# The update stage of a two-layer graph network: weights and first rows loaded earlier, products laid out for contiguous sums

**Profiler page.** One profiled execution on the slowest core, in us unless ns is written; L12 is line 12 of the kernel. 1 busy time (PEld: TensorE's weight loads), 2 busy tenths in 40 slices (PEclk: granted clock), 3 DMA queues, 4 the chain that ended last, 5 costly groups with the idle time before them and its releaser, 6 DMA issues. The chain is left out here.

```text
span 4535.9 us, 71046 instructions
## 1 busy us (share of the span) xinstructions
PE 3392.8 (75%) x16626; PEld 2225.0 (49%) x16626; DVE 2478.0 (55%) x5864; ACT 1773.5 (39%) x6538; POOL 3636.3 (80%) x2093
## 2 busy tenths in 40 slices
PE   7788777777777777777777777777765488888887
PEld 4566555555565565565655555555553122222222
DVE  4355444444444444444444444544443288888898
ACT  4133233223323322322332332232232377877786
POOL 1458888888888888888888888888887588888887
PEclk9888777777777777777777777778765699999998
DMA  7335554555555554555555555555555301111100
GB/s 207 100 80 103 92 96 87 93 94 89 94 94 93 92 94 87 92 95 96 89 91 94 89 97 91 91 93 95 91 89 80 67 24 41 31 39 31 36 27 13
DMA packets 679278, 371.36 MB, mean 82 GB/s; under 512 B 353555, under 2 KB 630342, under 8 KB 678631
## 3 DMA queue, kind: packets, MB, share of 16 engines
q0 software_dynamic: 421600, 138.91, 22.6%
q1 hardware_dynamic: 253732, 215.55, 19.7%
q10 hardware_dynamic: 3552, 12.34, 0.7%
HBM read 237.45 MB, written 126.35 MB: 80 GB/s over the span
## 5 line engine op out<-in xcount | busy, mean ns | idle before, releaser
L715 POOL DMA_INDIRECT sums<-msg_late,idx_now x850 | 1735.9, 2042 | 287.8 <-issue 232.7
L703 POOL DMA_INDIRECT gathered<-table,src_i x850 | 1075.3, 1265 | 406.2 <-issue 307.6
L1074 PEld LDWEIGHTS acc<-hot,msg 125*96 125x96 f32 (+1 forms) x6800 | 930.1, 213 | 558.7 <-issue 546.1
L1074 PE MATMUL acc<-hot,msg 125*96 125x64 f32 (+1 forms) x6800 | 932.6, 293 | 240.5 <-issue 165.6
L971 ACT ACTIVATE msg_late<-msg_ps 125x160 f32<-125x160 f32 x850 | 255.9, 301 | 1908.4 <-PE msg_ps L1100 1522.2
L768 DVE TENSOR_TENSOR msg<-w_ps,gathered 125x256 f32<-125x256 f32 x425 | 180.1, 424 | 1417.8 <-DMA gathered<-table,src_i 1131.1
L1353 ACT ACTIVATE y_terms<-ym,sums_in 125x64 f32<-125x64 f32 x3200 | 674.3, 397 | 147.1 <-PE ym L1428 146.0
L1100 PE MATMUL msg_ps<-window,turned_sb 80*125 80x160 f32 x1700 | 534.2, 404 | 94.0 <-ACT turned_sb L977 92.7
L1057 PE MATMUL w_ps<-fc,hid 128*125 128x448 f32 x850 | 554.4, 743 | 0.6 <-ACT hid L955 0.6
L1291 POOL TENSOR_TENSOR half<-terms 125x1024 f32<-125x1024 f32 x150 | 352.9, 2353 | 126.1 <-DVE terms L1492 111.8
L1093 PE MATMUL turned_ps<-same,hot_late 125*80 125x125 f32 x1700 | 405.0, 328 | 0.0
(11 more groups left out here) (187 smaller groups left out, 4544.3 us busy)
## 6 DMA issues: line engine op xcount, KB each, us to landing
src_rows<-in_src SPq DMA_DIRECT2D x170, 305.2 KB
window<-maps SPq DMA_DIRECT2D x850, 50.0 KB
maps<-maps SPq DMA_DIRECT2D x50, 390.6 KB
es<-in_edge_t SPq DMA_DIRECT2D x85, 187.5 KB
gathered<-table,src_i POOLq DMA_INDIRECT x850, 3.6
sums<-msg_late,idx_now POOLq DMA_INDIRECT x850
sums<-zeros ACTq DMA_DIRECT2D x24, 500.0 KB, 4.4
sums_in<-sums SPq DMA_DIRECT2D x36, 312.5 KB
```

Source lines behind the costliest of these rows:

```text
L703: pool.indirect_dma_start(gathered[:, n % BT, :], None, d["table0"][:, :], bass.IndirectOffsetOnAxis(ap=e["src_i"][:, n:n + 1], axis=0)) \
L715: pool.indirect_dma_start(d["sums1"][t % TABLES][:, :], bass.IndirectOffsetOnAxis(ap=e["idx_now"][:, g % 3, k:k + 1], axis=0), msg_late[:, ...
L1074: mm = pe.matmul(acc[0:m, c, :, ds(off, WIN)], msg[:, n % MSGS, col:col + m], hot[:, g % 2, k, 1:5, :], start=False, stop=(k == G - 1), sk ...
```

**Timings so far.**

| what | value |
|---|---|
| median of 3 runs | 4537.29 us |
| time of the profiled execution | 4537.64 us |
| span of the profiled execution | 4535.9 us |
| PE (matmul) busy | 3392.8 us, 75% |
| DVE (VectorE) busy | 2478.0 us, 55% |
| ACT (ScalarE) busy | 1773.5 us, 39% |
| POOL (GpSimd) busy | 3636.3 us, 80% |

**Task.**

```python
u0 = einsum('nu,nv,uvw->nw', xs, a0, Wu_ss) * INV64 + einsum('nui,nvi,uvw->nw', xv, a1, Wu_vv) * (INV_SQRT3 * INV32)
u1 = einsum('nu,nvi,uvw->nwi', xs, a1, Wu_sv) * INV_SQRT2048 + einsum('nui,nv,uvw->nwi', xv, a0, Wu_vs) * INV_SQRT2048
u0 = u0 + xs @ Lu_s * INV8
u1 = u1 + einsum('nui,uw->nwi', xv, Lu_v) * INV_SQRT32
return node_features + concatenate([u0, u1.reshape(n, 96)], axis=-1)
```

**Patch.**

- The update weights, the selector and the buffers of the update chunks are now allocated for the whole program. The weights are loaded, scaled and the selector made in the preparing stage, whose input buffer shrinks from 10 chunks to a ring of 7.
- The rows of the first update chunk except the sums are loaded by SyncE at the end of the edge pass, and waited for there.
- The first chunk's three tables are added on the vector engine and not on GpSimd. Its four turned matrices go to four PSUM banks and not through one.
- `y_terms` is written as `[w, v]` and not `[v, w]`, so that the sum over `v` reads contiguous elements; the scalar engine's 64 writes a block now have a stride of 64 elements.
- Of the three components of `terms`, the third is halved once and not twice, and its sum runs over 1024 and not 512 elements.
- Loads of node rows are cut into partitions 0 to 111 and 112 to 124.

```diff
+    for k in range(2):                       # prepare_stage, SyncE
+        part = slice(S * k, S * k + S)
+        sp.dma_start(u["w_ss"][part, :, :], a["wu_ss"][:, 32 * k:32 * k + 32, :]).then_inc(q["update"], 16)
...
-        x = sb_in(ctx, "x_in", [TE, K, CB, C])
+        x = sb_in(ctx, "x_in", [TE, XB, CB, C])
...
+                    if k + XB < K:
+                        sp.wait_ge(q["h"], CB * (k + 1))
+                        load(k + XB)
...
+                def scalar_weights():
+                    dve.wait_ge(q["update"], 112)
+                    dve.tensor_scalar(u["w_ss"][:, :, :], u["w_ss"][:, :, :], INV64, None, ALU.mult)
...
+                        if j == late(32):
+                            selectors()
+                        if j == late(33):
+                            scalar_weights()
+                        if j == late(34):
+                            vector_weights()
...
             for par in range(2):             # fused_pass, SyncE, after its last step
                 sp.wait_ge(s["stored"][par], 64 * ((BLOCKS + 1 - par) // 2))
+            load_chunk(sp, d, upd, s["prefetched"], 0, 4)
+            sp.wait_ge(s["prefetched"], CHUNK_LOADS)
...
+def load_chunk(sp, d, u, done, c, n):
+
+    par, first, last = c % 2, 4 * TE * c, 4 * TE * c + TE * n
+    sp.dma_start(u["parts"][:, par, :, 0:TE * n], d["parts_t"][:, :, first:last]).then_inc(done, 16)
+    for k in range(2):
+        sp.dma_start(u["hs_t"][S * k:S * k + S, par, 0:TE * n], d["scalars1_t"][:, first:last]).then_inc(done, 16)
+    for name, table in (("h_node", "h1"), ("kept", "kept1")):
+        for part in PARTS:
+            sp.dma_start(u[name][part, par, 0:n, :], d[table][first:last, :].rearrange("(b p) f -> p b f", p=TE)[part]) \
+                .then_inc(done, 16)
...
                 def halve(n, i):             # update_stage, GpSimd
                     k = 3 * n + i
+                    to = half if i < QUARTERED else whole
...
                     pool.wait_ge(q["halved"], k + 1)
+                    if i >= QUARTERED:
+                        return
...
-                    pool.tensor_tensor(y_half[:, :, :], y_terms[:, n % 2, 0:S // 2, :], y_terms[:, n % 2, S // 2:S, :],
+                    pool.tensor_tensor(y_half[:, :, :], y_terms[:, n % 2, :, 0:S // 2], y_terms[:, n % 2, :, S // 2:S],
                                        ALU.add).then_inc(q["y_halved"], 1)
...
-                add_tables(0)
...
-                            last = act.activation(y_terms[:, n % 2, v, :], ym[0:TE, Y_AT[pair], k, S * j:S * j + S],
+                            last = act.activation(y_terms[:, n % 2, :, v], ym[0:TE, Y_AT[pair], k, S * j:S * j + S],
                                                   ACT.Copy, scale=sums[:, c % 2, 0, b, v:v + 1])
...
-                        mm = pe.transpose(turned[:, TE * b:TE * b + TE], a_wide[:, b, 128 * r:128 * r + 128],
+                    at = first_turned[r] if c == 0 else turned
+                        mm = pe.transpose(at[:, TE * b:TE * b + TE], a_wide[:, b, 128 * r:128 * r + 128],
...
-                for w, k in ((w_ss[:, :, :], INV64), (w_vv[:, :, :], INV_SQRT3 * INV32),
-                             (w_sv[:, :], INV_SQRT2048), (w_vs[:, :], INV_SQRT2048)):
-                    dve.tensor_scalar(w, w, k, None, ALU.mult).then_inc(q["scaled"], 1)
+                def add_first_tables():
+                    dve.wait_ge(sums_in[0], 32 * TABLES)
...
-                    dve.tensor_reduce(vec[:, c % 2, b, V * i:V * i + V], quarter[:, i, :, :], AX.X, ALU.add) \
+                    dve.tensor_reduce(vec[:, c % 2, b, V * i:V * i + V], quarter[:, i, :, :] if i < QUARTERED else whole[:, :, :],
+                                      AX.X, ALU.add) \
...
-                    dve.tensor_reduce(y_sum[:, c % 2, b, :], y_half[:, :, :].rearrange("p v w -> p w v"), AX.X, ALU.add) \
+                    dve.tensor_reduce(y_sum[:, c % 2, b, :], y_half[:, :, :], AX.X, ALU.add) \
```

More of the change, by code:

```diff
@@ L109, in build @@
                           "back pre sig var std normed h split turned_h h_t lin_a lin_a_out lin_b lin_b_out "
-                          "turned_b parts")
+                          "turned_b parts prefetched")
         def several(name, n):
@@ L124, in build @@
         zeros_b = sb(top, "zeros_b", [128, 512], BF16)
+        upd = dict(
+            w_ss=sb(top, "w_ss", [128, 32, S]), w_vv=sb(top, "w_vv", [128, 8, S]), w_sv=sb(top, "w_sv", [128, 512]),
+            w_vs=sb(top, "w_vs", [128, 512]), sel_v=sb(top, "sel_v", [96, 8, 128], BF16),
+            parts=sb(top, "parts_in", [96, 2, 3, 4 * TE], BF16), h_node=sb(top, "h_node", [TE, 2, 4, C]),
+            kept=sb(top, "kept_in", [TE, 2, 4, C]), hs_t=sb(top, "hs_t_in", [128, 2, 4 * TE]),
+        )
         with ExitStack() as edges:
@@ L152, in build @@
                 )
-                prepare_stage(nc, a, d, sb, ps, sems, ident, ident_b, e, b, n_pass, cleared, N, T, passes_max)
+                prepare_stage(nc, a, d, sb, ps, sems, ident, ident_b, e, b, upd, n_pass, cleared, N, T, passes_max)
                 b.update(
@@ L179, in build @@
                 with nc.Fori(0, passes) as _:
-                    fused_pass(nc, a, d, s, e, b, ident, ident_b, cleared, T, N)
+                    fused_pass(nc, a, d, s, e, b, upd, ident, ident_b, cleared, T, N)
                     nc.all_engine_barrier(sems_to_clear=edge_sems)
-        update_stage(nc, a, d, sb, ps, sems, zeros_b, ident, N)
+        update_stage(nc, a, d, sb, ps, sems, upd, ident, N)
 def by_component(ap):
@@ L193, in node_blocks, with prepare_stage @@
     return ap.rearrange("(k b p) f -> p k b f", b=CB, p=TE)
-def prepare_stage(nc, a, d, sb_in, ps_in, sems, ident, ident_b, e, b, n_pass, cleared, N, T, passes_max):
+def prepare_stage(nc, a, d, sb_in, ps_in, sems, ident, ident_b, e, b, u, n_pass, cleared, N, T, passes_max):
     loaded = [sems("prep_", f"loaded{k}")[f"loaded{k}"] for k in range(N // (TE * CB))]
     q = sems("prep_", "weights stats aggr var std inv normed h turned h_t mm out stored0 stored1 stored2 "
-                      "iotas shaped zeroed set rows edges layer found worst tiles back chain late")
+                      "iotas shaped zeroed set rows edges layer found worst tiles back chain late "
+                      "update shaped_late")
     BLOCKS, K, PG, NG = N // TE, N // (TE * CB), T // BT, T // G
-    ROW = C + PRE
+    ROW, XB = C + PRE, 7
     zeros = e["zeros"]
     with ExitStack() as ctx:
-        x = sb_in(ctx, "x_in", [TE, K, CB, C])
+        x = sb_in(ctx, "x_in", [TE, XB, CB, C])
         stats, mv = sb_in(ctx, "stats", [TE, CB, 6]), sb_in(ctx, "mv", [TE, 2, CB, 2])
@@ L223, in prepare_stage @@
         drift, not_fast = sb_in(ctx, "drift", [PG, 2]), sb_in(ctx, "not_fast", [128, 1])
-        dst_i, rows_i = sb_in(ctx, "dst_i", [TE, T], I32), sb_in(ctx, "rows_i", [PG, BT, TE], I32)
-        rows = sb_in(ctx, "rows", [PG, BT, TE])
+        dst_i = u["hs_t"][0:TE, :, :].rearrange("p a n -> p (a n)").bitcast(I32)[:, 0:T]
+        rows_i, rows = [u[name][0:PG, :, :, :].rearrange("p a b f -> p (a b f)")[:, 0:BT * TE]
+                        .rearrange("p (t e) -> p t e", t=BT) for name in ("kept", "h_node")]
+        rows_i = rows_i.bitcast(I32)
         lo, hi = sb_in(ctx, "lo", [PG, 2, G]), sb_in(ctx, "hi", [PG, 2, G])
@@ L231, in prepare_stage @@
         diagonal, slots_i = sb_in(ctx, "diagonal", [128, 128], I32), sb_in(ctx, "slots_i", [TE, WIN], I32)
+        sel_i = u["parts"][:, :, :, :].rearrange("p a i n -> p (a i n)").bitcast(I32)[:, 0:8 * 128]
         order, number = sb_in(ctx, "order", [TE, TE], I32), sb_in(ctx, "number", [TE, 1], I32)
@@ L238, in prepare_stage @@
         FIND_AT, BACK_AT, CLEAR_AT = min(2, K - 1), min(3, K - 1), K // 3
-        PARTS = slice(0, 112), slice(112, TE)
         def chunk_of(ap, k):
@@ L252, in load @@
                     for part in PARTS:
-                        sp.dma_start(x[part, k, :, :], chunk_of(x_dram, k)[part]).then_inc(loaded[k], 16)
+                        sp.dma_start(x[part, k % XB, :, :], chunk_of(x_dram, k)[part]).then_inc(loaded[k], 16)
                 load(0)
@@ L260, in _ @@
                 sp.dma_start(rows_i[:, :, :], a["dst"].rearrange("(p t e) -> p t e", p=PG, t=BT)).then_inc(q["rows"], 16)
-                for k in range(2, K):
+                for k in range(2, min(XB, K)):
                     load(k)
@@ L272, in _ @@
                 sp.dma_start(b["m_v"][:, :], a["m_v"]).then_inc(q["layer"], 16)
+                for k in range(2):
+                    part = slice(S * k, S * k + S)
+                    sp.dma_start(u["w_ss"][part, :, :], a["wu_ss"][:, 32 * k:32 * k + 32, :]).then_inc(q["update"], 16)
+                    sp.dma_start(u["w_sv"][part, :], a["wu_sv"][:, 512 * k:512 * k + 512]).then_inc(q["update"], 16)
+                    sp.dma_start(u["w_vs"][part, :], a["wu_vs"][:, 512 * k:512 * k + 512]).then_inc(q["update"], 16)
```

(103 more changed lines are left out.)

**Effect.** New time over old: 0.9896, so faster.

The changed kernel took 4492.12 us (median of 6 runs, 4485.60 to 4511.77) against 4537.83 us of the kernel before beside it (6 runs). The ratio is 0.9896 with a 95% interval of 0.9874 to 0.9917: about 46 us faster. The forecast was 4463 us, within 4425 to 4510.

The account below looks back on a forecast made before the run. No engine was taken as full in the update stage; they hold each other up in order, the vector engine most. Gains 60 + 14 - 2 + 2 = 74 us gave 4463 us, 8 times in 10 within 4425 to 4510.

Parts of the forecast that it names:

- Steady part: Update stage: about 1.2 us a block saved, more than the vector engine's net 0.7; over 50 blocks 60 us.
- the stall: Update stage: the long sum stands in one step and stalls the tensor engine, so about 1.2 us a block, not 0.7.
- the estimate: Vector engine's sum over 2048 elements: 2.3 to 2.7 us contiguous against 3.70 strided, saving 1.0 to 1.4 a block.
- Start of the stage: Update stage's start: weight loads and selector gone, tables added on the vector engine, four banks without waiting; 14 us less.
- Preparing stage: Preparing stage: about 4 us of added vector work and later input chunks, 2 us lost.
- The way to the other side: Scalar engine's 64 strided slices a block: 0.30 us each from 0.21, time about 4625 us; slower at all had chance 0.08.

**Why the direction was right and the gain too large.**

**The main cause of the gain.** The change made the kernel about 46 us faster (4492.1 against 4537.8 us) because a chunk of four blocks in the update stage fell from 73.87 to 69.92 us, and the stage's start became 19 us shorter; 15.5 us of that were lost in the preparing stage. The 3.95 us a chunk have two sources of nearly equal size, each shown by itself. With the new layout alone the kernel before fell to 71.43 us a chunk (2.44 less, and 27 us in time). With the layout undone and the rest kept it was 71.92 (1.95 less). That is the work of the halving that GpSimd no longer does: with this halving alone put back the chunk took 71.41 us, the same as with the layout alone, so the other parts of the change add nothing there. The two sum to 4.39, and together they gave 3.95. Against the forecast of 74 us some 29 are missing: 12 from the first product to the end, 13.5 in the preparing stage and 8 in the edge pass, while the stage's start gave 5 more. The forecast range, 4425 to 4510 us, was wide enough to hold all of that.

**Steady part: the stall was there, but a second engine took part of what was saved.** The forecast was 1.2 us a block: 0.7 net on the vector engine, mostly from its long sum, and 0.5 more because that sum held up the tensor engine in one step. The block became 0.99 us shorter, 0.61 of that from the layout alone (2.44 / 4). The sum fell by 1.42 us (3.70 to 2.28), at the upper end of the estimate, and the vector engine's busy time by 0.90 us a block (16.29 to 15.38, its busy share times the block). The stall was real as well: before, the tensor engine's copies waited 22.3 us in 500 for the products, and after the change 2.6. The step that failed is the 0.5 us added for it, since the block gained less than 0.1 us beyond the vector engine's own saving. Before:

```profile
L1291 POOL TENSOR_TENSOR half<-terms 125x1024 f32<-125x1024 f32 x81 | 190.7, 2354 | 56.9 <-DVE terms L1492 49.2
...
L1492 DVE TENSOR_TENSOR terms<-ym,sums_in 125x1024 f32<-125x1024 f32 x81 | 96.8, 1216 | 19.3 <-POOL half L1291 19.3
...
L1410 PE MATMUL rep<-parts_in,sel_v 96*128 96x500 bf16 x161 | 64.2, 399 | 22.3 <-DVE prod L1519 22.3
```

After:

```profile
L1542 DVE TENSOR_TENSOR terms<-ym,sums_in 125x1024 f32<-125x1024 f32 x85 | 101.8, 1219 | 27.4 <-POOL whole L1337 22.8 <-POOL half L1337 4.3
...
L1458 PE MATMUL rep<-parts_in,sel_v 96*128 96x500 bf16 x171 | 68.1, 398 | 3.0 <-DVE prod L1573 2.6
```

What was left out is GpSimd: its halving frees the buffer that the vector engine's next `terms` need. With the layout alone the sum became shorter without any work taken from GpSimd, and the copies' wait for products was gone, but the vector engine's wait for GpSimd nearly doubled, from 19.3 to 37.0 us in 500. That is 0.6 us a block of the 1.42 saved in the sum. Taking 1.28 us a block from GpSimd and giving 0.53 back to the vector engine then paid: with the halving put back, the time rose from about 4494 (0.9896 of 4541.58) to 4509.7 us and the chunk from 69.92 to 71.41, although the vector engine had 20 us less work in 500. The two engines hand this buffer back and forth and share the limit: before, in the same 500 us, the vector engine waited 19.3 us for GpSimd and GpSimd 49.2 for the vector engine. From the first product to the end the gain was 49.7 us, with 41.7 of it between the stores of the first and the twelfth chunk and the rest at the two ends.

**Start of the stage: right, and larger than forecast.** From the start of the last scatter to the first product it took 40.2 us before and 21.2 after: 19 us against 14 forecast. The timelines split it. Between SyncE's first load of the stage and the addition of the tables there were 20.85 us before (3555.76 to 3576.61) and 6.34 after (3578.98 to 3585.32), so 14.5 us came with what no longer stands ahead of the sums or loads beside them (the weights, the selector, the chunk's other rows) and with the shorter issue of the sums' loads. From the addition to the first product it was 12.52 and then 8.17 us: the vector engine adds in 1.68 us where GpSimd took 3.14, and the four turns in four banks no longer wait for each copy. The forecast put 14 us on all of these together; what lies ahead of the addition gave that much alone. With the layout alone, which leaves the start as it was, the stretch took 40.5 us, and in the three runs that kept the new start 21.5 to 21.9, so the gain comes with the new start. Which share the earlier weights have in the 14.5 us, which the rows loaded earlier, and which the loads cut at 112 partitions, was not separated.

**Preparing stage: the step that was wrong.** The forecast gave 2 us for about 4 us of vector work and late input chunks. The first gather of the edge pass came 15.5 us later (146.7 to 162.2), and not by vector work: the scalings took 2.5 us in all and fitted between others. The seven weight loads stood in SyncE's queue ahead of the first stores of the tables. The first store went out at 53.15 in place of 42.81 us; the vector engine waited 10.4 us for a buffer that those stores had to empty, and 12.0 us for a flag that goes out to memory with the tile offsets and comes back behind them. In the kernel before it waited 5.2 us for the tensor engine at the first of these places and 0.25 us at the second. The vector engine's timeline after the change:

```profile
61.34 1.08 DVE L480 TENSOR_SCALAR rows_out<-proj,node_w 125x352 f32<-125x352 f32 x2 [10.36 <-DMA own<-rows_out]
...
86.50 0.15 DVE L415 TENSOR_SCALAR not_fast<-fast 128x1 f32<-128x1 f32 x1 [12.00 <-DMA fast<-fast_d]
```

With the same loads issued after the fourth chunk's stores the wait for the flag was 0.8 us and the first gather was at 148.3 us, while the two other runs with the loads ahead of the stores had it at 162.7 and 162.9. So the queue explains 13.9 of the 15.5 us and the ring of seven input chunks at most the rest. The forecast counted the moved work on the engine that scales the weights and not on the queue that fetches them.

**Edges.** The pass from first gather to last scatter was 7.9 us longer in the one profile after than in the one before. In six profiles it ran from 3398 to 3429 us, 3398 and 3402 in the two kernels without the prefetch, and 3406, 3410, 3412 and 3429 in the four with it. The prefetch itself is not the cause: it is issued at 3530.9 us, and 6.3 of the 7.9 us were already lost at the last gather, which starts at 3370.4. From the last gather to the last scatter the four with it took 197 to 205 us, the two without it 200 and 203. Whether the moved buffers cost something or this is mere spread was not tried and stays open.

**The way to the other side did not come.** The fear was that the scalar engine's writes with a stride of 64 elements would raise a slice from 0.21 to 0.30 us. A slice takes 0.214 us: the time from start to end of one rose from 0.392 to 0.463 us, but they overlap, and the rate is what counts. The price set on this fear was also somewhat high: 64 slices at 0.30 us and the engine's other 1.1 us a block make 20.3 us and not 20.6, so the 4625 us that went with it would be about 15 less.

**What to carry to other kernels.**

When two engines hand one buffer back and forth, relieve both: a saving on one of them can turn in part into a wait for the other, and giving work from the slower to the faster one can win even though the latter's busy time grows. Work that is moved ahead of a stage is not free because its engine is idle there: look at the queue that carries its loads, and put them behind the stores that others wait for. For a long sum, let the writer take the stride and the reader the contiguous elements, after checking what the writer's rate does.

**What the runs showed of the hardware.**

- A sum on the vector engine over 2048 f32 elements took 3.70 us with a stride of 64 elements (256 bytes) and 2.28 us contiguous, 1.81 against 1.11 ns an element. The Trainium skill, "SBUF — State Buffer", section "Door 1: The DMA port swizzle", says that SBUF works in lines of 16 bytes and that an access which crosses to a new line pays for it; these reads agree with it, in that the strided ones are slower. The scalar engine's writes with the same stride kept their rate, 0.214 against 0.211 us a slice of 64, which that sentence does not tell apart.
- The same addition of 125x384 elements, `result` from `kept_in` and `vec`, took 1.21 us in the kernel before and 0.67 after. Before, it began while GpSimd's `y_half` ran (3692.48 to 3697.00) and ended 0.54 us after that; after the change `y_half` was over when it began. From the timeline before:

```profile
3692.48 4.52 POOL L1302 TENSOR_TENSOR y_half<-y_terms 125x2048 f32<-125x2048 f32 x1
...
3696.33 1.21 DVE L1535 TENSOR_TENSOR result<-kept_in,vec 125x384 f32<-125x384 f32 x1
```

From the timeline after:

```profile
3690.36 4.51 POOL L1350 TENSOR_TENSOR y_half<-y_terms 125x2048 f32<-125x2048 f32 x1
...
3695.97 0.66 DVE L1589 TENSOR_TENSOR result<-kept_in,vec 125x384 f32<-125x384 f32 x1
```

  The Trainium skill, "SBUF — State Buffer", section "Who interferes with whom", says that a vector instruction with two inputs in SBUF contends with a GpSimd instruction that reads SBUF. The trace agrees. In the three kernels with the third component halved twice, this addition met `y_half` in each of the 12 full chunks; it took 1.17 to 2.23 us, the longer the earlier it began, and always ended 0.53 to 0.55 us after `y_half`. In the three kernels without that halving it never met it and took 0.66 to 0.68 us.
- SyncE's issue of two loads stretched to 12.36 us in the preparing stage (at 40.75 us, after 35 loads), against 0.96 us for the first two of the program. The kernel before shows such a stretch too, 12.59 us for the one load ahead of its first store (at 30.18 us, after 33 loads); the changed kernel has one of 13.60 us at 21.17 us and, behind the weight loads, that of 12.36. Everything written after it in the queue comes later: the first store went out at 53.15 us, and at 38.55 with the weight loads behind it.
